# Attention values taken from two steps back with a third set of exponential tiles; scan tree with root and reciprocal on 128x128

## The edit

In attention `pT` has three sets of four tiles where it had two. `values` keeps its place in the middle of a step, but multiplies the exponentials of two steps back. ScalarE waits for `values` of three steps back before it writes a set again, and empties the accumulator of a pair one step later.

In the scan tree, for the 15 combines of 256 columns or more, the four quarters of the sums of squares go to four groups of 32 partitions, so that a tile of 512 columns becomes 128x128. Root and reciprocal work on this tile. A new TensorE product with a selecting matrix (`selq`) spreads the result over all partitions again, ScalarE copies it out of PSUM, and VectorE multiplies as before. The root's tile in PSUM has two slots instead of four and is filled with ones once, and `selq` (256 KB) is loaded at the start of the stage.

```diff
         negm = m.sb("negm", [P, 2, 2 * PT_])
         mp = m.sb("mp", [P, 2, 4 * PT_], BF16)
         mT = m.sb("mT", [4 * PT_, 2, P], BF16)
-        pT = m.sb("pT", [P, 8, CW])
+        pT = m.sb("pT", [P, 12, CW])
         oT = m.sb("oT", [P, 2, CW])
         r1 = m.sb("r1", [P, 256])
         ps_s = m.ps("ps_s", [P, 2, N])
...
                 for s in range(PT_):
                     if s == MAX_AT and i + 1 < PAIRS:
                         evac_max(i + 1)
-                    if PT_ * i + s >= 2:
-                        act.wait_ge(s_pv, PT_ * i + s - 1)
+                    if PT_ * i + s >= 3:
+                        act.wait_ge(s_pv, PT_ * i + s - 2)
                     for n in range(4):
                         k = turn(i, s, n)
                         act.wait_ge(s_p, k + 1)
-                        nc.scalar.activation(pT[:, (s % 2) * 4 + n, :], ps_p[:, k % SLOTS, :], ACT.Exp,
+                        nc.scalar.activation(pT[:, (PT_ * i + s) % 3 * 4 + n, :], ps_p[:, k % SLOTS, :], ACT.Exp,
                                              scale=SCALE).then_inc(s_e, 1)
-                    if s == 0 and i:
+                    if s == 1 and i:
                         evac_out(i - 1)
             evac_out(PAIRS - 1)
 
...
                 for n, (h, half) in enumerate(ORDER):
                     g = 32 * (2 * h + half)
                     last = nc.tensor.matmul(ps_o[g:g + DH + 1, :], vx[:, b * H + 2 * hp + h, s, :],
-                                            pT[:, (s % 2) * 4 + n, :], start=(s == 0), stop=(s == PT_ - 1))
+                                            pT[:, (PT_ * i + s) % 3 * 4 + n, :], start=(s == 0), stop=(s == PT_ - 1))
                 last.then_inc(s_pv, 1)
 
             for t in range(PT_):
...
                     j, t = (i + 1, s + LEAD) if s + LEAD < PT_ else (i + 2, s + LEAD - PT_)
                     if s == MAX_AT and i + 1 < PAIRS:
                         maxT(i + 1)
-                    for h in range(2):
-                        for half in range(2):
-                            by_key(i, s, 2 * h + half)
-                            if j < PAIRS:
-                                by_query(j, t, h, half)
-                        if h == 0 and (i or s):
-                            values(*((i, s - 1) if s else (i - 1, PT_ - 1)))
+                    for n in range(4):
+                        by_key(i, s, n)
+                        if j < PAIRS:
+                            by_query(j, t, n // 2, n % 2)
+                        if n == 1 and PT_ * i + s >= 2:
+                            values((PT_ * i + s - 2) // PT_, (s - 2) % PT_)
+            values(PAIRS - 1, PT_ - 2)
             values(PAIRS - 1, PT_ - 1)
 
 
...
     return combines, copies
 
 
-def:
+WIDE = 256
+
+
+def scan_pipeline(combines, *steps):
+
+    done = [0] * len(steps)
+
+    def advance(k, upto):
+        while done[k] < upto:
+            steps[k][1](done[k])
+            done[k] += 1
+
+    def finish(upto):
+        for c in range(upto):
+            for k in range(len(steps)):
+                advance(k, c + 1)
+
+    for g, (*_, need, _) in enumerate(combines):
+        finish(need)
+        for k, (lag, _) in enumerate(steps):
+            advance(k, g + 1 - lag)
+    finish(len(combines))
+
+
+def stage_scan_tree(nc, sems, K, W, Q):
 
     E_, Y = Q["E"], Q["Y"]
     RING = 4
...
     with st:
         m = Pool_(nc, st, sems, "sc")
         sq = m.sb("sq", [P, RING, CW])
+        rb = m.sb("rb", [P, 2, CW])
+        selq = m.sb("selq", [P, 4, P])
         eps = m.sb("eps", [P, 1])
         ps_z = m.ps("ps_z", [P, RING, CW])
-        ps_m = m.ps("ps_m", [P, RING, CW])
+        ps_m = m.ps("ps_m", [P, 2, CW])
+        ps_b = m.ps("ps_b", [P, 2, CW])
+        s_w = m.sem("s_w")
         s_eps = m.sem("s_eps")
+        s_b = m.sem("s_b")
+        s_bc = m.sem("s_bc")
         block = st.enter_context(nc.Block())
         combines, copies = scan_combines()
+        wide = [g for g, (_, per, n, *_) in enumerate(combines) if per * n >= WIDE]
 
         def view(x, b, per, n):
             level, first, step = x
             return E_[level][:, b:b + per, first:first + step * (n - 1) + 1:step]
 
-        def flat(t, g):
+        def flat(t, g, ring=RING):
             _, per, n = combines[g][:3]
-            return t[:, g % RING, 0:per * n].rearrange("p (b n) -> p b n", n=n)
-
-        def cols(t, g):
+            return t[:, g % ring, 0:per * n].rearrange("p (b n) -> p b n", n=n)
+
+        def cols(t, g, ring=RING):
             _, per, n = combines[g][:3]
-            return t[:, g % RING, 0:per * n]
-
-        def pipeline(first, second):
-
-            for g, (*_, need, _) in enumerate(combines):
-                if g and need == g:
-                    second(g - 1)
-                first(g)
-                if g and need < g:
-                    second(g - 1)
-            second(len(combines) - 1)
+            return t[:, g % ring, 0:per * n]
+
+        def quarters(g):
+
+            _, per, n = combines[g][:3]
+            w = -(-per * n // 4)
+            return [(j, j * w, min(w, per * n - j * w)) for j in range(4)]
+
+        def narrow(t, g, ring=RING):
+
+            return t[:, g % ring, 0:quarters(g)[0][2]]
+
+        @block.sync
+        def _(sp):
+            sp.dma_start(selq[:, :, :], W["selq"]).then_inc(s_w, 16)
+            sp.wait_ge(s_w, 16)
 
         @block.tensor
         def _(pe):
...
 
             def sums(g):
                 pe.wait_ge(s_sq, g + 1)
-                nc.tensor.matmul(cols(ps_m, g), K["ones"][:, :], cols(sq, g), start=True, stop=True
-                                 ).then_inc(s_m, 1)
-            pipeline(z, sums)
+                if g >= 2:
+                    pe.wait_ge(s_rt, g - 1)
+                if g in wide:
+                    for j, at, n in quarters(g):
+                        last = nc.tensor.matmul(ps_m[32 * j:32 * j + 32, g % 2, 0:n], K["ones"][:, 0:32],
+                                                sq[:, g % RING, at:at + n], start=True, stop=True)
+                else:
+                    last = nc.tensor.matmul(cols(ps_m, g, 2), K["ones"][:, :], cols(sq, g), start=True, stop=True)
+                last.then_inc(s_m, 1)
+
+            def spread(g):
+                if g not in wide:
+                    return
+                k = wide.index(g)
+                if k == 0:
+                    pe.wait_ge(s_w, 16)
+                pe.wait_ge(s_rc, g + 1)
+                if k >= 2:
+                    pe.wait_ge(s_bc, k - 1)
+                for j, at, n in quarters(g):
+                    last = nc.tensor.matmul(ps_b[:, k % 2, at:at + n], selq[:, j, :], sq[:, g % RING, 0:n],
+                                            start=True, stop=True)
+                last.then_inc(s_b, 1)
+
+            scan_pipeline(combines, (0, z), (1, sums), (2, spread))
 
         @block.scalar
         def _(act):
-            act.wait_ge(s_eps, 1)
+            act.wait_ge(s_eps, 2)
 
             def squares(g):
                 act.wait_ge(s_z, g + 1)
...
 
             def roots(g):
                 act.wait_ge(s_m, g + 1)
-                nc.scalar.activation(cols(sq, g), cols(ps_m, g), ACT.Sqrt, bias=eps[:, 0:1],
-                                     scale=1.0 / D).then_inc(s_rt, 1)
-            pipeline(squares, roots)
+                of, to = (narrow(ps_m, g, 2), narrow(sq, g)) if g in wide else (cols(ps_m, g, 2), cols(sq, g))
+                nc.scalar.activation(to, of, ACT.Sqrt, bias=eps[:, 0:1], scale=1.0 / D).then_inc(s_rt, 1)
+
+            def copies_back(g):
+                if g not in wide:
+                    return
+                k = wide.index(g)
+                act.wait_ge(s_b, k + 1)
+                if k >= 2:
+                    act.wait_ge(s_o, wide[k - 2] + 1)
+                _, per, n = combines[g][:3]
+                nc.scalar.activation(rb[:, k % 2, 0:per * n], ps_b[:, k % 2, 0:per * n], ACT.Copy).then_inc(s_bc, 1)
+            scan_pipeline(combines, (0, squares), (1, roots), (2, copies_back))
 
         @block.gpsimd
         def _(pool):
...
         @block.vector
         def _(dve):
             nc.vector.memset(eps[:, :], SCAN_EPS).then_inc(s_eps, 1)
-            for g, (b, per, n, _, _, dst, _, _) in enumerate(combines):
+            nc.vector.memset(ps_m[:, :, :], 1.0).then_inc(s_eps, 1)
+
+            def turned(g):
                 dve.wait_ge(s_rt, g + 1)
-                nc.vector.reciprocal(cols(sq, g), cols(sq, g)).then_inc(s_rc, 1)
-                dve.wait_ge(s_rc, g + 1)
-                nc.vector.tensor_tensor(out=view(dst, b, per, n), in0=flat(ps_z, g), in1=flat(sq, g),
+                r = narrow(sq, g) if g in wide else cols(sq, g)
+                nc.vector.reciprocal(r, r).then_inc(s_rc, 1)
+
+            def scaled(g):
+                b, per, n, _, _, dst, _, _ = combines[g]
+                if g in wide:
+                    k = wide.index(g)
+                    dve.wait_ge(s_bc, k + 1)
```

(14 more changed lines are left out.)

## What the kernel has to compute

```python
# attention: B, N, D = 4, 1024, 128; H = 16; Dh = 8
scores = jnp.einsum('bhnd,bhmd->bhnm', q, k) * scale
attn = jax.nn.softmax(scores, axis=-1)
out = jnp.einsum('bhnm,bhmd->bhnd', attn, v)

# scan: T = 1024 tokens behind one identity token, EPS = 1e-8
def rms(z):
    return z * jax.lax.rsqrt(jnp.mean(z * z, axis=-1, keepdims=True) + EPS)
def combine(left, right):
    z = left @ P1.T + right @ P2.T
    return rms(z)
h = jax.lax.associative_scan(combine, seq, axis=1)
```

## Where the time went without the edit

| what | value |
|---|---|
| time, median of 3 (lowest to highest) | 1826.41 us (1825.33 to 1830.8) |
| the profiled execution: its own time, span | 1841.09 us, 1839.4 us |
| attention, 313 to 988 us: PE, DVE, ACT busy of 675 us | 578.95, 596.57, 519.72 us |
| attention: granted TensorE clock | 0.97 of full speed |
| scan tree, 1527 to 1672 us: PE, DVE, ACT busy of 145 us | 79.18, 67.24, 25.21 us |
| scan tree: granted TensorE clock | 0.65 of full speed |

### One profiled run, no edit

The page is one execution under the profiler, slowest core; times in us unless marked ns, Lnnn a source line. Parts: engine busy times, 40 slices in busy tenths (PEclk is TensorE's granted clock), DMA queues, the critical chain, the costliest instruction groups (busy, mean ns, idle before and its releaser), DMA issues. The chain is left out here.

```text
span 1839.4 us, 25816 instructions
## 1 busy us (share of the span) xinstructions
PE 1359.4 (74%) x8200; PEld 647.7 (35%) x8201; DVE 1194.8 (65%) x2145; ACT 825.1 (45%) x1693; POOL 292.3 (16%) x432
## 2 busy tenths in 40 slices
PE   4769866788888888888888757999871666555456
PEld 4446534111111111111111045666561452323425
DVE  5424367788888888888888064344468456238753
ACT  3122235288888888888888513222340121111202
POOL 0611333121022002200000003311601200000030
PEclk9989878599999999999999666999975788566578
DMA  7111111111111221111210034111100000000001
GB/s 260 40 41 51 36 45 19 15 21 23 22 22 24 25 25 23 23 22 23 25 25 6 4 100 136 35 46 43 47 3 9 2 4 0 0 0 1 1 9 47
DMA packets 47020, 59.98 MB, mean 33 GB/s; under 512 B 14560, under 2 KB 33632, under 8 KB 45760
## 3 DMA queue, kind: packets, MB, share of 16 engines
q1 hardware_dynamic: 41088, 45.49, 11.9%
q0 software_dynamic: 5824, 13.12, 2.4%
HBM read 26.32 MB, written 16.25 MB: 23 GB/s over the span
## 5 line engine op out<-in xcount | busy, mean ns | idle before, releaser
L1263 DVE TENSOR_REDUCE at_negm<-at_ps_s 128x1 f32<-128x1024 f32 x512 | 606.0, 1220 | 74.0 <-PE at_ps_s L1307 70.2
L1292 ACT ACTIVATE at_pT<-at_ps_p 128x512 f32<-128x512 f32 x1024 | 535.9, 603 | 140.7 <-PE at_ps_p L1320 140.7
L1320 PE MATMUL at_ps_p<-a_QT,a_KT 50*128 50x512 bf16 x1024 | 319.0, 390 | 53.2 <-ACT at_pT L1292 27.9
L1307 PE MATMUL at_ps_s<-a_KT,a_QT 48*128 48x512 bf16 x1024 | 342.4, 396 | 5.6 <-DVE at_negm L1263 3.0
L1341 PE MATMUL at_ps_o<-at_pT,a_vx 128*9 128x512 f32 x2048 | 275.7, 611 | 39.4 <-ACT at_oT L1280 21.0
L1320 PEld LDWEIGHTS at_ps_p<-a_QT,a_KT 50*128 50x128 bf16 x1024 | 75.7, 94 | 392.1 <-ACT at_pT L1292 365.1
L1232 POOL TENSOR_TENSOR at_mp<-at_negm,g_zero 128x16 bf16<-128x16 f32 x32 | 6.9, 215 | 628.0 <-DVE at_negm L1263 462.1
L2134 DVE RECIPROCAL sc_sq<-sc_sq 128x512 f32<-128x512 f32 (+14 forms) x27 | 55.0, 2036 | 77.6 <-ACT sc_sq L2116 77.6
L1307 PEld LDWEIGHTS at_ps_s<-a_KT,a_QT 48*128 48x128 bf16 x1024 | 75.5, 94 | 66.6 <-DVE at_negm L1263 49.2
L1341 PEld LDWEIGHTS at_ps_o<-at_pT,a_vx 128*9 128x9 f32 x2048 | 31.6, 89 | 114.4 <-ACT at_pT L1292 107.4
L2096 PE MATMUL sc_ps_z<-s_E,g_XY 128*128 128x512 f32 (+14 forms) x54 | 31.3, 670 | 51.9 <-DVE s_E L2136 49.7
(11 more groups left out here) (487 smaller groups left out, 2322.7 us busy)
## 6 DMA issues: line engine op xcount, KB each, us to landing
g_xwgu<-xwgu SPq DMA_DIRECT2D x4, 1536.0 KB, 18.2
a_QT<-a_parts SPq DMA_DIRECT2D x64, 48.0 KB
a_KT<-a_parts SPq DMA_DIRECT2D x64, 48.0 KB
g_xwd<-xwd SPq DMA_DIRECT2D x4, 768.0 KB, 20.8
g_w<-w SPq DMA_DIRECT2D x2, 1408.0 KB, 7.5
Hs<-far_zb SPq DMA_DIRECT2D x4, 640.0 KB, 14.4
Ys<-far_zb SPq DMA_DIRECT2D x4, 640.0 KB, 18.2
fax_hs<-Hs SPq DMA_DIRECT2D x18, 128.0 KB
```

The source lines that it names most:

```text
L1263: nc.vector.tensor_reduce(out=negm[:, u, at:at + 1], in_=ps_s[:, h, :], axis=AX.X, op=ALU.max, negate=True).then_inc(s_mx, 1)
L1292: nc.scalar.activation(pT[:, (s % 2) * 4 + n, :], ps_p[:, k % SLOTS, :], ACT.Exp, scale=SCALE).then_inc(s_e, 1)
L1307: mm = nc.tensor.matmul(ps_s[:, h, half * CW:(half + 1) * CW], QT[r, i % RING, t * P:(t + 1) * P], KT[r, i % RING, half * CW:(half + 1) * ...
L1320: nc.tensor.matmul(ps_p[:, k % SLOTS, :], KT[r, i % RING, s * P:(s + 1) * P], QT[r, i % RING, half * CW:(half + 1) * CW], start=True, stop ...
```

## Forecast, written ahead of the run

In attention VectorE was taken as nearest its limit, with its reductions bounding the step after the change. Gains of 43 us in attention and 3 us in the scan tree, from 1826.4 us, gave 1780 us, between 1770 and 1798 us.

## On the chip

The kernel now needs 2.8% less time.

| | before | after |
|---|---|---|
| median time | 1828.61 us (4 runs, 1825.33 to 1836.91) | 1778.72 us (4 runs, 1775.45 to 1781.77) |
| ratio | | 0.972, 95% interval 0.9682 to 0.9759 |
| the profiled execution: span | 1839.4 us | 1780.1 us |
| attention loop, from the first transposed maxima to the last emptied accumulator | 693.4 us | 660.3 us |
| scan tree | 145.8 us | 128.1 us |

The spans of the two profiled executions differ by 59 us: 33 us in the attention loop, 18 us in the scan tree and 8 us spread over stages that the change doesn't touch. The profiled execution of before took 1841.09 us, longer than any of the four timed ones.

What follows compares the result with a forecast made beforehand.

Steps and rivals of the forecast that it cites:

- its two terms: Whole kernel: 43 us gained in attention and 3 us in the scan tree.
- The wait that was removed: Attention: a loop through TensorE and ScalarE sets the 2.54 us step; values from two steps back remove its 0.18 us wait.
- What bounds the step afterwards: Attention: the remaining loop takes about 2.24 us, so VectorE's two reductions bound the step at 2.36 us.
- How many steps gain: Attention: 0.18 us over 256 steps is 46 us, 43 us taken; 28 us idle at pair ends stay nearly whole.
- The reciprocal in the scan tree: Scan tree: 3.35 us for 512 columns becomes about 0.9 us for 128; with 0.3 us from the root, 2.7 us gained.
- Where several combines overlap: Scan tree: VectorE's 4.0 us per combine falls, but TensorE takes over at about the same.
- The three that stand alone in their level: Scan tree: a combine alone in its level gains nothing or loses up to 1 us.
- The spreading: Scan tree: eight passes of at least 0.25 us each at the low clock, with a 0.60 us copy 2.6 us or more.

## Afterwards

### Why the total was right, and its two terms were not

The change made values take the exponentials of two steps back, with a third set of tiles, and did root and reciprocal of the scan tree on 128x128 tiles. The kernel went from 1828.6 to 1778.7 us; 1780 us was forecast. The main cause is attention: with its part alone the kernel took 1796.7 instead of 1829.3 us, 33 us less. The part in the scan tree alone gave 19 us. The forecast had 43 us and 3 us. That its sum came out was luck: two errors of 10 and 16 us stood against each other.

**The wait that was removed: right.** Before, a loop set the step at 2.54 us: last exponential, values, next tile by key, its exponential, one more. The trace after shows values without that wait, 2.37 us apart: their weights waited 0.39 us for ScalarE before, and wait for no engine now.

**What bounds the step afterwards: wrong, with little effect on the sum.** The forecast took the remaining loop as 2.24 us and so VectorE's two reductions, 2.36 us, as the limit. The loop has 0.32 us from the tile by key to values, not 0.22 us, then 0.98 us to the next tile by key, 0.42 us to its exponential, and 0.65 us from the start of that exponential to the tile that takes its slot, not 0.62 us: 0.32 + 0.98 + 0.42 + 0.65 = 2.37 us. With half of VectorE's work left out the kernel took 1777.7 us, 1 us less, and the step stayed at 2.38 us. The reductions can also follow one another faster than was read: two of them in 2.36 us is the length of two records, of which the last takes 1.22 us, so that they start 1.14 us apart. The right size of the step came from two errors that cancel. What the runs show is that VectorE does not set it; that the loop does rests on this sum, as no run changed the number of slots.

**How many steps gain: the wrong term in attention.** The forecast multiplied 0.18 us by all 256 steps, 46 us, took 43 us of it, and let the 28 us at the ends of pairs stand beside it. But 2 of the 8 steps of a pair are set by other waits, for the emptied accumulator (0.77 us of idle VectorE) and behind the transposed maxima (0.29 us). These have the same idle times before and after. Only 6 of 8 steps went from 2.54 to 2.37 us: 6 x 0.17 us = 1.0 us in each of 32 pairs, 33 us, which is what a pair shows (21.23 to 20.23 us) and what the run with attention alone measured. That the first of these stops is its own wait was shown by moving it: with the accumulator emptied where ScalarE is idle anyway, between the second and the third exponential, the stop shrank from 0.77 to 0.22 us and the kernel took 1761.7 us, 17 us less. The place of the second behind the transposed maxima is read from the trace alone.

**The reciprocal in the scan tree: right.** The forecast had 2.4 us saved per combine; the profile shows 3.35 and 0.95 us. With a second reciprocal that puts this time back in all 15 combines, the kernel took 1819.7 us, 41 us more, for 34 us more work on VectorE. The scan tree took 40 us more, of which TensorE, at a lower clock, was busy 13 us longer; so, as an estimate from these two numbers, at least 27 us are the longer wait for VectorE itself, and this work lies on the chain of most combines.

**Where several combines overlap: the wrong term in the scan tree.** The forecast let TensorE take over from VectorE "at about the same" 4.0 us per combine. TensorE did take over, but at 3.25 us: 1.90 us of products, 0.36 us of sums and 0.99 us of spreading, each from its start to the start of the next. The levels of two and four combines hold 12 of the 15 wide ones and became 15 us shorter (23.9 to 18.8, 14.4 to 10.7 and 37.9 to 31.6 us). The three that stand alone in their level, which were forecast to gain nothing or lose up to 1 us, gave 2.5, -0.3 and 0.4 us. Three things were missing or mis-sized, as follows.

**The sums of squares: left out of the forecast.** Four quarters that go to four groups of 32 columns run side by side: 0.43 us for eight passes at the high clock and 0.65 us at the low one, where the old sums took 1.02 and 2.08 us. The evidence stood in the trace of before, in which eight passes of 512 columns for the four `values` products took 1.05 us. With the same quarters made at full width (1.05 and 2.07 us) the kernel took 1787.2 us, 8.5 us more. The Trainium skill, "TensorE: Matmul & The Clock Gate", section "Why this matters for your kernels", has such products run at once in distinct column groups and gives 2.38 times for three; the trace agrees that they run at once, and by the two durations at the high clock it is 2.4 times here for four.

**The spreading: mis-sized.** It was taken at the low clock, at least 0.25 us a pass, 2.0 us, and with the copy 2.6 us. It took 1.16 us at the high clock in the overlapped combines and 1.18 us in one that stands alone. It took about 2.07 us only where TensorE was at the low clock, and 1.6 to 1.8 us in two places with the clock in between.

**The clock: not in the forecast.** In the first stretch of the scan tree, where combines overlap, the granted clock rose from 0.84 to 1.00 of full speed, and in the last from 0.77 to 0.88. TensorE's pauses there are shorter, since VectorE gives results back earlier: 1.41 us ahead of the first combine of the second level, where it was 3.55 us. Over the whole scan tree the clock was 0.71 in all four profiled kernels with the new one as it stands, against 0.65 and 0.68 in the two with the old one. With VectorE's time put back it was 0.63, and one and the same spreading, behind a pause of 3.88 us instead of 1.47 us, took 2.08 instead of 1.18 us. The Trainium skill says on the same page, section "What's actually happening", that the default state is throttled and that activity releases it; the direction agrees with these stretches. Not all of the scan tree is at the high clock now: in the combine alone in its level shown above the products of 512 columns still ran at 1.2 GHz (1.91 us for two passes against 1.06 us at 2.4 GHz).

Not settled: how the 19 us of the scan tree divide between shorter durations and the higher clock, because every edit that changes the one changes the other.

### What to carry to other kernels

When a wait that sets an ordinary step is removed, count the steps that it sets: steps whose end is set by another wait gain nothing, so the idle time of those is not to be added to the gain but taken out of it. Add up the remaining loop with its small hand-overs before naming the next limit; an engine that shows no idle time can still be paced by another, and taking half its work away settles it in one run. When a long operation is narrowed by putting quarters into partition groups, price the product that makes the quarters too: in four column groups it is a gain of its own. Before two durations of TensorE are compared, look at a neighbouring product of known length on either side: the clock can differ between them.

### What was not expected of the hardware

- Eight float32 passes of 128 columns into four groups of 32 partitions took 0.43 us at the high clock and 0.65 us at the low one; the same eight at full width took 1.05 and 2.07 us. In the combine alone in its level the 0.43 us stand 0.7 us behind products at the low clock (1.91 us for two passes), so there the clock rose between the two.
- Two reductions of 128x1024 stand in the profile as 2.36 us, but start 1.14 us apart; the record of a single one is 1.22 us long, so that neighbouring records overlap by 0.08 us.
